# Value rows kept on the chip at layer starts, head sums in another order, and row factors spread by TensorE in row tiles

### What is the reference?

```python
def _gat(x, adj, W, a):                       # layer 1, twice; H = 4 heads, D = 64
    h = einsum('nf,hfd->hnd', x, W)
    f1, f2 = einsum('hnd,hd->hn', h, a[:, :D]), einsum('hnd,hd->hn', h, a[:, D:])
    e = leaky_relu(f1[:, :, None] + f2[:, None, :], 0.2)
    att = softmax(where(adj > 0, e, NEG), axis=-1)
    return elu(einsum('hnm,hmd->hnd', att, h))      # heads put side by side
# layer 0: one head of 256 features, values are the rows themselves, no elu
# layer 2: 8 heads of 32, logits + gate * sum_f Wc[h, f] * |curv[i, f] - curv[j, f]|
# layer 3: 4 heads of 64, a zero score also counts as no edge, plus bias and a projection of the input
x = x + layer(relu(layernorm(x)))             # for each of the four
```

### What was edited?

Four things. (1) The first ring of value rows is copied by ScalarE from `hs` in SBUF straight to the ring, which now lives from `prepare` into `attend` (all layers but layer 2); the first wait of TensorE on these DMAs is dropped. (2) The row factors are spread in row tiles: the partitions are cut in 2 tiles of 64 rows (4 of 32 in layer 3, `nonzero`), each writes narrower pieces to its own bank, and ScalarE puts the pieces together. (3) In the layers with elu (1a, 1b) TensorE sums the weights of an odd block ahead of its contraction, inside the loop over groups of 8 blocks alone; the second group is taken out of that loop and keeps the old order like the first, so two of the four groups of each tile have the new one. (4) At the end of layer 2 the last 512 rows are written into x in SBUF, without the store and the load, and part of the reload of x waits for less.

```diff
+    ABREAST = 4 if nonzero else 2
+    T, PIECES = P // ABREAST, ABREAST * BANK // P
...
+            def first_values():
+                act.wait_ge(s_scaled, 2)
+                act.copy(layer["values"][:], hs[:, 0:layer["ring"], 0:CX])
             def keep_broadcast(target, first):
-                for h in range(nh):
-                    for c in range(BW):
-                        n = first + h * BW + c
-                        act.wait_ge(s_bc, n + 1)
-                        act.copy(target[:, 0, h, c * BANK:(c + 1) * BANK], ps[:, n % RINGS, :]).then_inc(s_be, 1)
+                pieces = target[:, 0].rearrange("p h (b n) -> p (h b) n", n=P)
+                for k in range(nh * BW):
+                    n, group, e = first + k, k // ABREAST, k % ABREAST
+                    act.wait_ge(s_bc, first + (group + 1) * ABREAST)
+                    act.copy(pieces[:, group * PIECES:(group + 1) * PIECES, e * T:(e + 1) * T],
+                             ps[:, n % RINGS, :].rearrange("p (b n) -> p b n", n=T)).then_inc(s_be, 1)
+                    if target is rowf and not pair and k == min(4, nh * BW) - 1:
+                        first_values()
...
             def broadcast(columns, first):
-                for h in range(nh):
-                    for c in range(BW):
-                        n = first + h * BW + c
-                        at_least(pe, s_be, n - RINGS + 1)
-                        for i in range(BANK // P):
-                            b = c * (BANK // P) + i
-                            ins = pe.matmul(ps[:, n % RINGS, i * P:(i + 1) * P], columns[:, h, b:b + 1].broadcast_to([P, P]),
-                                            ident[:], start=True, stop=True)
-                        ins.then_inc(s_bc, 1)
+                for n in range(first, first + nh * BW, ABREAST):
+                    at_least(pe, s_be, n + ABREAST - RINGS)
+                    for i in range(PIECES):
+                        piece = (n - first) // ABREAST * PIECES + i
+                        h, b = piece // (width // P), piece % (width // P)
+                        for e in range(ABREAST):
+                            part = slice(e * T, (e + 1) * T)
+                            ins = pe.matmul(ps[:, (n + e) % RINGS, i * T:(i + 1) * T],
+                                            columns[part, h, b:b + 1].broadcast_to([T, P]), ident[part, part],
+                                            start=True, stop=True)
+                            if i == PIECES - 1:
+                                ins.then_inc(s_bc, 1)
...
-                sp.dma_start(aux[:, k % RING, :],
+                    sp.dma_start(aux[:, k % RING, :],
...
-                pe.wait_ge(s_val[k % RING], (it * (NB // RING) + t * (UN // RING) + k // RING + 1) * 16)
+                if not (isinstance(it, int) and isinstance(t, int) and it == 0 and t * UN + k < RING):
+                    pe.wait_ge(s_val[k % RING], (it * (NB // RING) + t * (UN // RING) + k // RING) * 16)
...
+                sums_first = elu and k % 2 == 1 and not isinstance(t, int)
                 if nh > 1:
+                    if sums_first:
+                        pe.wait_ge(s_w, first_w + n + nh)
+                        head_sums()
                     for pair in range(nh // 2):
...
-                    bank_free(5)
-                    ins = sum_weights([a[:, F + h:F + h + 1].broadcast_to([P, 32]) for h in range(nh)],
-                                      [w[:, (k * nh + h) % 8, :] for h in range(nh)], start)
+                    if not sums_first:
+                        ins = head_sums()
...
-                with pe.Fori(1, NT) as t:
+                if elu:
+                    for k in range(UN):
+                        contract(it, 1, k)
+                with pe.Fori(2 if elu else 1, NT) as t:
...
                 if q == 2:
-                    sp.wait_ge(s_xo, 16 * NIT2)
...
+                    sp.wait_ge(s_pv, NIT2 * NB + AR)
+                    sp.wait_ge(s_ws, NIT2 * NB + 2)
+                    sp.wait_ge(s_xo, 16 * (NIT2 - 1))
+                part = slice(q * NB // 4, min((q + 1) * NB // 4, NB - IB2))
...
-                    ins = dve.tensor_tensor(xr[:, b], xr[:, b], att, ALU.add)
+                    rows = xr[:, b] if it + 1 < NIT2 else x[:, NB - IB2 + 2 * r:NB - IB2 + 2 * r + 2, :]
+                    ins = dve.tensor_tensor(rows, xr[:, b], att, ALU.add)
...
+                layer["values"] = own("values", [P, layer["ring"], F + nh])
```

More of the change, by code:

```diff
@@ L557, in sb @@
             return ctx.enter_context(nc.sbuf_tensor(f"{name}_att_{what}", shape, dt))
-        rowf, adj, raw = layer["rowf"], layer["adj"], layer.get("raw")
+        rowf, adj, raw, aux = layer["rowf"], layer["adj"], layer.get("raw"), layer["values"]
         ot = sb("ot", [P, 6, BANK])
@@ L564, in attend @@
         arows = sb("arows", [P, N], I32)
-        aux = sb("aux", [P, RING, CX])
         w = sb("w", [P, 8, IT])
@@ L598, in tile_in @@
                                  adj_t[bass.ds(j * P, P), bass.ds(it * IT, IT)]).then_inc(s_adj[k % RING], 16)
-                sp.dma_start(aux[:, k % RING, :],
-                             layer["aux"][bass.ds(j, 1), :, :].rearrange("a p c -> (a p) c")
-                             ).then_inc(s_val[k % RING], 16)
+                    sp.dma_start(aux[:, k % RING, :],
+                                 layer["aux"][bass.ds(j, 1), :, :].rearrange("a p c -> (a p) c")
+                                 ).then_inc(s_val[k % RING], 16)
             for t in range(NT):
@@ L932, in bank_free, with head_sums @@
                         pe.wait_ge(s_ev, (it - 1) * 6 + c + 1)
+                def head_sums():
+                    bank_free(5)
+                    return sum_weights([a[:, F + h:F + h + 1].broadcast_to([P, 32]) for h in range(nh)],
+                                       [w[:, (k * nh + h) % 8, :] for h in range(nh)], start)
+                sums_first = elu and k % 2 == 1 and not isinstance(t, int)
                 if nh > 1:
+                    if sums_first:
+                        pe.wait_ge(s_w, first_w + n + nh)
+                        head_sums()
                     for pair in range(nh // 2):
@@ L939, in contract @@
                                 h = 2 * pair + e
-                                pe.matmul(ps[64 * e:64 * e + 64, 2 * pair + c, :], a[:, 64 * h:64 * h + 64],
+                                ins = pe.matmul(ps[64 * e:64 * e + 64, 2 * pair + c, :], a[:, 64 * h:64 * h + 64],
                                           w[:, (k * nh + h) % 8, c * BANK:(c + 1) * BANK],
                                           start=start, stop=False, skip_group_check=True)
-                    bank_free(5)
-                    ins = sum_weights([a[:, F + h:F + h + 1].broadcast_to([P, 32]) for h in range(nh)],
-                                      [w[:, (k * nh + h) % 8, :] for h in range(nh)], start)
+                    if not sums_first:
+                        ins = head_sums()
                 else:
@@ L1161, in _ @@
                 if q == 2:
-                    sp.wait_ge(s_xo, 16 * NIT2)
-                sp.dma_start(x[:, q * NB // 4:(q + 1) * NB // 4, :], x_rows[:, q * NB // 4:(q + 1) * NB // 4, :]
-                             ).then_inc(pair["x_back"][q], 16)
+                    sp.wait_ge(s_pv, NIT2 * NB + AR)
+                    sp.wait_ge(s_ws, NIT2 * NB + 2)
+                    sp.wait_ge(s_xo, 16 * (NIT2 - 1))
+                part = slice(q * NB // 4, min((q + 1) * NB // 4, NB - IB2))
+                sp.dma_start(x[:, part, :], x_rows[:, part, :]).then_inc(pair["x_back"][q], 16)
         @block.gpsimd
@@ L1168, in _ @@
             pool.sem_inc(s_xd, 1)
-            for it in range(NIT2):
+            for it in range(NIT2 - 1):
                 pool.wait_ge(s_xa, it + 1)
```

### What did one profiled run look like?

The page is one execution under the profiler, slowest core; times in us unless marked ns, Lnnn a source line. Parts: engine busy times, 40 slices in busy tenths (PEclk is TensorE's granted clock), DMA queues, the critical chain, the costliest instruction groups (busy, mean ns, idle before and its releaser), DMA issues. The chain is left out here.

```text
span 5826.6 us, 106394 instructions
## 1 busy us (share of the span) xinstructions
PE 5525.3 (95%) x38643; PEld 3193.9 (55%) x38643; DVE 5157.1 (89%) x5866; ACT 3392.1 (58%) x5952; POOL 25.9 (0%) x50
## 2 busy tenths in 40 slices
PE   7999899998999996999999999999999997899998
PEld 4444422224222325888888888888888886222222
DVE  6767888887998885999999999999999996899998
ACT  1000211112011115998989898989989893788886
POOL 0000000000000000000000000000000000000000
PEclk9999999999999997999999999999999998999999
DMA  5554456653666555545454444445454441443433
GB/s 161 187 184 133 167 208 244 215 202 130 236 219 214 186 200 100 73 54 73 55 73 53 70 60 66 61 57 72 54 75 53 59 57 57 144 129 105 130 102 102
DMA packets 400136, 701.91 MB, mean 120 GB/s; under 512 B 35553, under 2 KB 311361, under 8 KB 391617
## 3 DMA queue, kind: packets, MB, share of 16 engines
q1 hardware_dynamic: 386474, 600.45, 44.0%
q0 software_dynamic: 5760, 71.31, 3.2%
q10 hardware_dynamic: 7680, 27.15, 1.3%
HBM read 597.24 MB, written 101.55 MB: 120 GB/s over the span
## 5 line engine op out<-in xcount | busy, mean ns | idle before, releaser
L1384 PE MATMUL ps<-pair_coef,l_att_diff 121*128 121x128 f32 x16384 | 1920.9, 278 | 41.2 <-DMA l_att_diff<-krow 29.7
L1384 PEld LDWEIGHTS ps<-pair_coef,l_att_diff 121*128 121x128 f32 x16384 | 1871.5, 193 | 145.0 <-ACT x L1195 80.3
L1278 DVE SCALAR_TENSOR_TENSOR x<-pair_rowf,j_part,x 128x512 f32<-128x512 f32 x2048 | 1379.1, 745 | 66.3 <-ACT x L1195 65.9
L1185 ACT ACTIVATE l_att_diff<-pair_cj,j_part 96x256 f32 (+1 forms) x3328 | 1432.9, 502 | 0.0
L1195 ACT ACTIVATE x<-ps 128x1024 f32<-128x1024 f32 x1024 | 1037.3, 1013 | 261.4 <-PE ps L1384 261.3
L1288 DVE TENSOR_TENSOR l_att_wsum<-l_att_wsum,x 128x3072 f32<-128x3072 f32 x248 | 830.8, 3350 | 0.0
L739 DVE SCALAR_TENSOR_TENSOR l1a_att_w<-l1a_own_rowf,j_part,l1a_own_adj 128x1024 f32<-128x1024 f32 x512 | 622.5, 1280 | 90.9 <-PE ps L917 76.0
L739 DVE SCALAR_TENSOR_TENSOR l1b_att_w<-l1b_own_rowf,j_part,l1b_own_adj 128x1024 f32<-128x1024 f32 x512 | 622.3, 1280 | 78.5 <-PE ps L917 65.6
L739 DVE SCALAR_TENSOR_TENSOR l_att_w<-l_own_rowf,j_part,l_att_edges 128x1024 f32<-128x1024 f32 x512 | 623.7, 1280 | 16.7 <-DVE l_att_edges L732 11.9
L635 ACT ACTIVATE l_att_edges<-l_own_raw,j_part 128x1024 int8<-128x1024 f32 x512 | 547.6, 1149 | 93.7 <-DVE l_att_w L739 93.3
L940 PE MATMUL ps<-l_att_w,l_att_aux 128*64 128x512 f32 x2048 | 503.2, 617 | 80.3 <-DVE l_att_w L739 77.1
(11 more groups left out here) (292 smaller groups left out, 3863.4 us busy)
## 6 DMA issues: line engine op xcount, KB each, us to landing
l_own_adj<-adj_t_dram SPq DMA_DIRECT2D x256, 512.0 KB, 3.9
l1a_own_adj<-adj_t_dram SPq DMA_DIRECT2D x128, 512.0 KB, 4.1
l1b_own_adj<-adj_t_dram SPq DMA_DIRECT2D x128, 512.0 KB, 4.1
l_att_diff<-less SPq DMA_DIRECT2D x128, 512.0 KB
l1a_att_arows<-adj_dram SPq DMA_DIRECT2D x16, 2048.0 KB, 9.4
less<-l1a_att_arows POOLq DMA_DIRECT2D x16, 2048.0 KB, 8.1
l1b_att_arows<-adj_dram SPq DMA_DIRECT2D x16, 2048.0 KB, 9.6
less<-l1b_att_arows POOLq DMA_DIRECT2D x16, 2048.0 KB, 8.1
```

The lines of the kernel that those rows point to most:

```text
L1185: ins = act.activation(diff[0:KD, e, g, :], columns, ACT.Relu, bias=ci[:, col:col + 1])
L1278: dve.scalar_tensor_tensor(rows, rowf[:, it % 2, h, :], knee[:, bass.ds(t * TJ + k, 1), h], rows, ALU.max, ALU.mult).then_inc(s_w, 1)
L1384: ins = pe.matmul(ps[:, 2 * (c % 2) + g // 4, col:col + P], diff[0:KM, e, c * CG + g, (k % 2) * P:(k % 2 + 1) * P], coef[:, it % 2, c * CG ...
```

### What were the times without the change?

| what | value |
|---|---|
| time, median of 3 runs | 5830.34 us (5826.79 to 5832.52) |
| the profiled execution | 5828.24 us, span 5826.6 us |
| PE busy | 5525.3 us, 95% |
| DVE busy | 5157.1 us, 89% |
| ACT busy | 3392.1 us, 58% |
| matmuls of the two parts of a block in layer 1a (L940, L917) | 470.5 and 246.1 us |
| spreading of the row factors in layer 1a (L327) | 7.3 us |

### What was expected?

PE sets the pace in plain attention loops, PE, DVE and ACT together in the pairwise layer. Gains 8.2 + 7 + 14 + 5.5 less 3 for row tiles give 31.7 us less, 5799 us, range 5785 to 5824.

### Faster or slower?

New time over old: 0.9944, so faster.

The changed kernel takes 5797.01 us (median of 4 runs, 5794.81 to 5801.88) beside 5830.98 us for the kernel before in the same set of runs: 34 us less, a ratio of 0.9944 with a 95% interval of 0.9927 to 0.9961. In a second set it took 5796.99 beside 5827.12 us, ratio 0.9947 (0.9930 to 0.9964). The profiled span fell from 5826.6 to 5796.6 us.

The account below looks back on a forecast made before the run.

Parts of the forecast that it names:

- 9 less 2 for DVE: Layers 1a and 1b, sums reordered: 9 us a layer saved, counted as 7; DVE needs 4.87 us plus a semaphore's time.
- The rival with 68 us: Row-factor spreading, all layers: row tiles' weight loads served serially, 68 us lost, about 5864 us; slower overall given 0.09.
- Its other term: Row-factor spreading: banks come in twos or fours, last copies end 0.6 to 1.8 us later, about 3 us over the layers.

### Why was the prediction right?

The prediction said 31.7 us less, 5799 us; measured were 34 us less, 5797 us (30 in a second set of runs). The gain has three sources, each shown by undoing it alone, and one part of the change takes some of it back. The mechanisms of the three were the predicted ones; the row tiles' cost was not, and that the total came so close is in part luck, as their sizes show.

**The order of the sums in layers 1a and 1b is the largest source by the medians: 18.0 us.** The prediction read from the old timeline that each change between 64-column and 32-column tiles costs 0.14 us, and that the new order saves one change per block in 64 of 128 blocks, 9 us a layer, of which it counted 7. With the old order put back alone the kernel took 5814.95 us and not 5797.0. The changed kernel's two blocks in the new order take 10.59 us where two in the old take 10.88, 0.145 us a block or 9.3 a layer, and 2 x 9.3 = 18.6 us. From first to last weights the two layers together took 17.6 us less than with the old order by the changed kernel's first profile, and 14.5 less by its second; the profiled spans differ by 11.7. The Trainium skill, TensorEngine Tiling (Array Packing), section Key Properties, says that changing the tiling mode drains TensorE; the trace agrees in so far as a change costs time, 0.145 us each, and shows no drain as such. The 7 us a layer of the prediction, 9 less 2 for DVE, were too few by the medians (9.0 a layer) and within the spread of the stretches (6.5 to 9.9). DVE did not set the pace: it still waited 79.3 us in layer 1a, most of it for PE (90.9 before):

```profile
L751 DVE SCALAR_TENSOR_TENSOR l1a_att_w<-l1a_own_rowf,j_part,l1a_own_adj 128x1024 f32<-128x1024 f32 x512 | 622.5, 1280 | 79.3 <-PE ps L929 53.4 <-PE ps L963 13.1 <-DMA l1a_own_adj<-adj_t_dram 10.9
```

This is a line of the groups of instructions: busy us, mean ns, then the idle time before them and what ended it. That the loop became shorter by a turn is not the cause: it stayed shorter in the kernel that lost the 18 us. What stays open is the exact size, since that kernel and the changed one were timed in different sets.

**Value rows copied in SBUF: 14 to 17 us when undone, about 12 over the kernel before.** The prediction counted 8.2 us in layer 0 and 3.5 us in each of layers 1a and 1b, 15.2 in all. With the rows read by DMA again the kernel took 5814.08 us, 17.1 longer, 14.1 by the profiled spans: 8.1 in layer 0, 3.1 in 1a and 2.5 in 1b. The mechanism is the predicted one: PE waited for a DMA that ended behind the first weight tile. Against the kernel before, the changed kernel's two profiles show less: 6.9 and 8.1 us in layer 0, and from the first weights to the second block 1.6 and 1.9 us in layer 1a (12.1 before) and 3.2 and 1.7 in 1b (12.5 before), 11.7 us in either profile. So the 3.5 us were too many, by more than undoing shows. PE comes out of its wait with the clock granted at 0.50, at 1.2 GHz, and the first block's contraction takes 5.0 to 6.5 us where one at the full clock takes 3.65; the prediction had taken 0.43 us a group from blocks at the full clock. The old kernel's first contraction ran in part at the half clock as well (5.60 and 5.46 us in layers 1a and 1b), so that part could not be gained. With the rows by DMA but the row tiles kept it took 6.54 and 6.37 us, which is a part of what undoing overstates.

**The end of layer 2: 6 to 9 us, said to be 5.5.** With the last rows stored and read back again the stretch to layer 3's column maximum grew from 99.2 to 106.7 us, 7.5 us, and the kernel from 5797.0 to 5806.2 (6.0 by the profiled spans). The mechanism was the stated one, the barrier waiting for the store and the weight loads crowded behind it. The crowding was mis-sized: it alone is 2.4 us, since layer 3's first work with the weights on DVE began 6.9 us after the issue of their load with the reload of x ahead of it, and 4.6 without.

**The row tiles cost 7.3 us (9.7 by the profiled spans) and bring nothing that shows; the prediction said 3.** It held that loading 128 columns of weights bounds each small matmul, so that narrower pieces gain nothing if the row tiles load side by side. That is what the trace shows while the clock is full: 128 records of 64x64 take 7.36 us where 64 of 128x128 took 7.31. The Trainium skill, TensorEngine Tiling (Array Packing), section Key Properties, says that tiles execute weight loads and matmuls in parallel; the trace agrees, with twice the records in the same time. The rival with 68 us, loads served one after another, did not happen. Its other term, that the last copies end 0.6 to 1.8 us later, shows as 0.8 us in layer 1a (16.2 us from the column maximum to the first weights with row tiles, 15.4 without). What the prediction missed is the clock. In layer 3 the granted clock falls from 1.00 to 0.50 some 3 us into the spreading and stays there, while PE is shown busy throughout each of the two spreadings, and these take 11.24 and 13.88 us in place of 7.38 and 7.41. The way to the first weights of layer 3 took 40.1 us with row tiles and 32.3 with the whole columns put back alone; that kernel took 5789.68 us, with the clock at 1.00 through both spreadings. The stretch grew by 7.8 us where the spreadings grew by 10.3; what hid the rest is not shown. Two tiles of 64 rows in place of four of 32 in layer 3 changed nothing (5797.54 us, the same fall), so it is the row tiles as such in that place, and not how narrow they are. Why the clock fell is not shown.

Summed, 18.0 + 17.1 + 9.2 - 7.3 = 37.0 us by medians, and 30 to 34 us were measured for the whole. The profiled executions alone give 11.7 + 14.1 + 6.0 - 9.7 = 22.1 us, so a single part is known to some 3 us, the first one to 6. Part of the excess by medians is that undoing the copy costs more than the copy brought. The total of the prediction came out close because errors stood against each other: the row tiles' cost, 4 us more than said, and some 3 us too many for the copies, against up to 4 us too few for the order of the sums and up to 4 us too few for the end of layer 2.

Left open: why the clock held at 1.00 through the 7.36 us of row tiles in layers 1a and 1b and fell after 3 us in layer 3. No experiment here varied what PE did just before them; the last section has what the traces add.

### What carries over to other kernels?

Where TensorE alternates between two tile widths and sets the pace, pair the work of equal width across neighbouring steps of the loop: 0.145 us for each change saved here added up to the largest part of the gain. At a stage boundary look at what ended the first wait of the bounding engine; if it is a DMA that brings back data still in SBUF, a copy of 1.1 to 1.9 us on an idle engine saved 7 to 9 us in layer 0; where DVE's weights or the half clock come next, as in layers 1a and 1b, it saved 1.6 to 3.2. Splitting a small matmul into row tiles brought nothing here, where 128 weight columns were loaded for every piece, and it must be judged with the granted clock beside it.

### What was not expected of the hardware?

In layer 3 the granted clock fell from 1.00 to 0.50 some 3 us into 25 us of work on row tiles (11.24 and 13.88 us, with 2.5 us between them), with 64-row and with 32-row tiles alike, and stayed at 1.00 when the same data was spread by 128x128 matmuls. With four 32-row tiles abreast a record came every 28 ns at the full clock (69 in 1.93 us) and every 45 ns at the half (45 and 44 in 2.00 us). In layer 1a, where the clock held during the row tiles, it was already at 0.50 when the next contraction began:

```profile
627.00:631.00 4.00, 4.00 (x74) 3.90 (x70) 3.21 (x2) 3.00 (x5) 0.00 (x0) 1.00 1.04 333
636.00:640.00 4.00, 2.60 (x6) 0.76 (x8) 4.00 (x5) 0.00 (x0) 0.00 (x0) 0.50 0.39 117
```

These are stretches of the changed kernel: start and end, us, then busy us (records) of PE, PEld, DVE, ACT and POOL, the granted clock, the share of DMA and GB/s. The second holds the first contraction of layer 1a, which took 6.18 us and not 3.65. That alone is no mark of the row tiles: with whole columns put back it took 6.42 us. But the clock fell sooner behind them. In the kernel before the spreading of layer 1a ended at 637.47, in the changed one at 631.04:

```profile
639.30:641.30 2.00, 0.00 (x0) 0.00 (x0) 0.66 (x1) 0.00 (x0) 0.00 (x0) 1.00 1.05 348
641.30:643.30 2.00, 0.00 (x0) 0.00 (x0) 2.00 (x3) 0.00 (x0) 0.00 (x0) 0.81 1.06 319
```

```profile
630.70:632.70 2.00, 0.80 (x9) 0.37 (x5) 0.00 (x0) 1.36 (x3) 0.00 (x0) 0.90 1.04 338
632.70:634.70 2.00, 0.00 (x1) 0.00 (x0) 0.29 (x1) 0.00 (x0) 0.00 (x0) 0.50 1.06 344
```

The first two stretches are of the kernel before, the other two of the changed one. By stretches of 0.5 us, the clock fell 4.5 to 5.4 us after the end of the spreading of layers 1a and 1b in the two profiles with whole columns, and 0.8 to 2.2 us after it in the six with row tiles (once 3.9). So the row tiles went with an earlier fall in these layers too, though not during the spreading. Why is not shown.
